# Scores before values in causal attention, and earlier normalisation in a feed-forward stage

**Trace summary.** One profiled execution on the slowest core, in us unless ns is written; L12 is line 12 of the kernel. 1 busy time (PEld: TensorE's weight loads), 2 busy tenths in 40 slices (PEclk: granted clock), 3 DMA queues, 4 the chain that ended last, 5 costly groups with the idle time before them and its releaser, 6 DMA issues.

```text
span 4339.3 us, 30638 instructions; the slowest of 8 cores (4309.5 to 4339.3 us)
## 1 busy us (share of the span) xinstructions
PE 2324.2 (54%) x8584; PEld 758.8 (17%) x8584; DVE 1265.6 (29%) x3292; ACT 839.9 (19%) x841; POOL 5.3 (0%) x31
## 2 busy tenths in 40 slices
PE   0274557445754456644556455744567445574446
PEld 0121222112211112111122112211222112221112
DVE  1333442124321144201234334222442113420104
ACT  0003100420024300244300220034001441004440
POOL 0000000000000000000000000000000000000000
PEclk9985787558855578655678668755866557775568
DMA  5310001001100011000011000100101000110000
GB/s 177 133 59 3 22 30 49 3 3 39 59 2 2 2 39 39 20 2 2 1 39 49 12 13 30 58 2 3 35 24 39 2 3 21 36 42 2 2 1 21
DMA packets 34938, 121.56 MB, mean 28 GB/s; under 512 B 4053, under 2 KB 14293, under 8 KB 28634
## 3 DMA queue, kind: packets, MB, share of 16 engines
q1 hardware_dynamic: 27866, 69.26, 4.7%
q10 hardware_dynamic: 6912, 50.33, 3.2%
HBM read 92.32 MB, written 23.07 MB: 27 GB/s over the span
## 4 chain that ended last, share of the span: by engine, by line
PE 39%; DVE 24%; ACT 14%; issue 12%; DMA 8%; DVEq 2%; ACTq 0%; SPq 0%; POOLq 0%
ACT PT L591 12%; PE PSA L680 10%; PE PSA L689 5%; PE PSA L301 4%; PE PSA L441 3%; PE PSA L487 3%; PE PSA L463 3%; DVE PT L600 3%; DMA XC<-x 2%; PE PSA L358 2%; DVE RBB L644 2%; DVE JUNK L406 2%; DVE XC L409 2%; PE PSA L363 2%; DMA out<-XC 2%
## 5 line engine op out<-in xcount | busy, mean ns | idle before, releaser
L591 ACT ACTIVATE PT<-PSA,MBCC 128x2048 bf16<-128x2048 f32 x320 | 629.7, 1968 | 882.6 <-PE PSA L689 863.2
L680 PE MATMUL PSA<-PT,VB 128*65 128x512 bf16 (+1 forms) x1024 | 433.3, 573 | 682.5 <-ACT PT L591 357.2
L301 PE MATMUL PSA<-IDE,XN 128*128 128x128 bf16 x768 | 185.2, 241 | 609.5 <-DVE XN L290 502.2
L600 DVE TENSOR_TENSOR PT<-PT,TRI 128x128 bf16<-128x128 bf16 x512 | 115.3, 225 | 1332.0 <-ACT PT L591 1289.3
L358 PE MATMUL PSA<-WS_T,XNT 128*128 128x512 bf16 x1024 | 308.0, 455 | 191.9 <-DVE XC L409 164.0
L680 PEld LDWEIGHTS PSA<-PT,VB 128*65 128x65 bf16 x1024 | 132.4, 153 | 976.6 <-issue 958.7
L363 PE MATMUL PSA<-WE_T,XNT 128*128 128x512 bf16 x1024 | 257.9, 397 | 0.0
L277 ACT ACTIVATE STAT<-STAT 128x1 f32<-128x1 f32 x96 | 19.5, 203 | 1029.1 <-DVE STAT L273 1029.1
L689 PE MATMUL PSA<-QT,KT 64*128 64x512 bf16 (+3 forms) x1024 | 215.7, 518 | 0.0
L301 PEld LDWEIGHTS PSA<-IDE,XN 128*128 128x128 bf16 x768 | 77.4, 101 | 719.9 <-issue 719.9
L621 PE MATMUL PSA<-PT,VB 128*65 128x256 bf16 (+1 forms) x256 | 52.6, 360 | 242.0 <-DVE PT L600 242.0
(11 more groups left out here) (96 smaller groups left out, 1794.7 us busy)
## 6 DMA issues: line engine op xcount, KB each, us to landing
WSTR<-wscr ACTq DMA_DIRECT2D x48, 1024.0 KB, 4.9
XC<-x SPq DMA_DIRECT2D x32, 512.0 KB
out<-XC SPq DMA_DIRECT2D x32, 512.0 KB, 2.7
wscr<-STGB SPq DMA_DIRECT2D x6, 1024.0 KB
STG<-wts SPq DMA_DIRECT2D x1, 4096.0 KB
STG<-wte SPq DMA_DIRECT2D x1, 4096.0 KB
STG<-wtp SPq DMA_DIRECT2D x1, 4096.0 KB
STG<-wtq SPq DMA_DIRECT2D x1, 4096.0 KB
```

Source lines behind the costliest of these rows:

```text
L301: last_pe = S.op("tensor", lambda e, slot=slot, dc=dc, pv=pv: e.transpose(pv, XN[:, slot, dc * 128:(dc + 1) * 128], IDE[:, :]), wait=(("s_ ...
L591: return S.op("scalar", lambda e, o=o, i=i: e.activation(o, i, AF.Exp, bias=MBCC[:, :]), wait=w, inc="s_sc")
L600: ms = S.op("vector", lambda e, sl=sl, off=off: e.tensor_mul(PT[:, sl, off:off + 128], PT[:, sl, off:off + 128], TRI[:, :]), wait=(("s_sc" ...
L680: e.matmul(PSA[0:65, ob(h) * 512 + off:(ob(h) + 1) * 512], VB[:, j, h, :], PT[:, sl, off:512], start=(j == 0), stop=(j == kend - 1))
```

**Starting point.**

| what | value |
|---|---|
| time, median of 3 runs | 4350.76 us (4342.45 to 4353.43) |
| the profiled execution's own time | 4340.93 us |
| its span, slowest core (core 5) | 4339.3 us |
| spans of the 8 cores | 4309.5 to 4339.3 us |
| PE busy | 2324.2 us (54%) |
| DVE busy | 1265.6 us (29%) |
| ACT busy | 839.9 us (19%) |
| mean granted TensorE clock | 0.686 to 0.704 |

**Reference program.**

```python
# x: (16, 2048, 1024), 16 heads of 64
x = x + 0.5 * ffn(layernorm(x))
x = x + attention(layernorm(x))
x = x + 0.5 * ffn(layernorm(x))

def attention(x):
    q, k, v = (x @ W.T + b  for each of Wq, Wk, Wv), split into 16 heads
    att = q @ k.T * 0.125, causal mask, softmax
    return (att @ v) @ Wp.T + bp

def ffn(x):
    scores = softmax(x @ W_gate)                 # 7 experts
    w = top2(scores); w = w / w.sum()
    return x @ W_shared.T + (w[0] + w[1]) * (x @ W_expert.T) + bias
```

**Modification.** In attention the fused entry `emit_pvss` (value matmuls of step jp - 1, then score matmuls of step jp) goes. Each step now emits the score matmuls of step jp (`emit_ss`), the exponential and masks, and then the value matmuls of step jp - 1 (`emit_pvv`), as TensorE entries of their own. In the feed-forward the statistics and normalisations of tiles 0, 1 and 2 are emitted ahead of the transposes of tile 0, and that of tile 3 behind the transposes of tile 1; before, tile 0 was transposed first, tile 1 normalised next, tile 2 behind the transposes of tile 1 and tile 3 behind those of tile 2.

```diff
--- before.py
+++ after.py
@@ -332,13 +332,15 @@
             evac_ms = {}
             gate_ms = {}
             mm_ms = {}
-            lnh["full"](0)
             for t in range(NT):
                 lnh["pre"](t)
             ap = {}
-            if 1 not in lnh["applied"]:
-                lnh["applied"][1] = True
-                ap[1] = lnh["apply"](1, lnh["exps"][1])
+            for t in range(3):
+                if t not in lnh["applied"]:
+                    lnh["applied"][t] = True
+                    ap[t] = lnh["apply"](t, lnh["exps"][t])
+            if 0 in ap:
+                lnh["transpose"](0, ap[0])
             for u, (t, oh) in enumerate([(t, oh) for t in range(NT) for oh in range(2)]):
                 slot = u % 2
                 bs, be = slot * 2, slot * 2 + 1
@@ -375,9 +377,9 @@
                         lnh["transpose"](t + 1, ap[t + 1])
                     else:
                         lnh["full"](t + 1)
-                    if t + 2 < NT and (t + 2) not in lnh["applied"]:
-                        lnh["applied"][t + 2] = True
-                        ap[t + 2] = lnh["apply"](t + 2, lnh["exps"][t + 2])
+                    if t == 0 and 3 not in lnh["applied"]:
+                        lnh["applied"][3] = True
+                        ap[3] = lnh["apply"](3, lnh["exps"][3])
 
                 if oh == 0:
                     gv = bank(gb, 7, (t // 2) * 8)
@@ -661,40 +663,6 @@
                 o_free_dv[h % 2] = ot
                 return ot
 
-            def emit_pvss(he, ho, jp, ee, me, mo):
-                w = [("s_sc", ee)]
-                if me:
-                    w.append(("s_dv", me))
-                if mo:
-                    w.append(("s_dv", mo))
-                if jp == 1:
-                    w.append(("s_dv", o_free_dv[0]))
-                    w.append(("s_dv", o_free_dv[1]))
-                hp = he // 2
-
-                def fn(e, he=he, ho=ho, jp=jp, hp=hp):
-                    for h in (he, ho):
-                        for j in (2 * jp - 2, 2 * jp - 1):
-                            off = off_of(j)
-                            sl = 4 * (h % 2) + (j % 4)
-                            e.matmul(PSA[0:65, ob(h) * 512 + off:(ob(h) + 1) * 512],
-                                     VB[:, j, h, :], PT[:, sl, off:512],
-                                     start=(j == 0), stop=(j == kend - 1))
-                    instr = None
-                    for h in (he, ho):
-                        hb = 64 * (h % 2)
-                        for j in (2 * jp, 2 * jp + 1):
-                            off = off_of(j)
-                            b = 2 * (h % 2) + (j % 2)
-                            instr = e.matmul(bank(b, 512 - off, off),
-                                             KT[hb:hb + 64, hp, j * 128:(j + 1) * 128],
-                                             QT[hb:hb + 64, hp, off:512],
-                                             start=True, stop=True)
-                    return instr
-                pv = S.op("tensor", fn, wait=w, inc="s_pe")
-                pt_last_pv[(jp - 1) % 2] = pv
-                return pv
-
             ot_last = 0
             for hp2 in range(HPN):
                 he, ho = 2 * hp2, 2 * hp2 + 1
@@ -710,12 +678,13 @@
                 sb_free[0] = ee
                 prev = (0, ee, ee, me, mo)
                 for jp in range(1, JP):
-                    pjp, pee, peo, pme, pmo = prev
-                    s_ms = emit_pvss(he, ho, jp, pee, pme, pmo)
+                    s_ms = emit_ss(he, ho, jp)
                     ee = emit_expb(jp, s_ms)
                     me = emit_masks(he, jp, ee)
                     mo = emit_masks(ho, jp, ee)
                     sb_free[0] = ee
+                    pjp, pee, peo, pme, pmo = prev
+                    emit_pvv(he, ho, pjp, pee, peo, pme, pmo)
                     prev = (jp, ee, ee, me, mo)
                 pjp, pee, peo, pme, pmo = prev
                 pv = emit_pvv(he, ho, pjp, pee, peo, pme, pmo)
```

**After the run.** Faster: a run takes 13.8% less time than it did.

The changed kernel takes 3731.1 us (median of 9 runs, 3726.16 to 3758.32; a tenth took 3765.42 us and is not in the median). Over the same period the kernel before took 4331.88 us (median of 10 runs); the time ratio is 0.8618, 95% interval 0.8593 to 0.8642. That is 601 us less, against a forecast of 3785 us with a range of 3700 to 3875.

A forecast was written before the change was run, and what follows sets the result against it. The prediction took attention's serial chain, with ScalarE waiting for scores, as the bound. From 4350.8 us it took 542 (waits), 8 (feed-forward) and 15 (clock gain against late value matmuls), giving about 3785 us, range 3700 to 3875.

The forecast's parts named there:

- the forecast's main term: Attention: ScalarE's 863.2 us of waiting for scores, in 256 waits, falls to 321 us; 542 us saved.
- The period: Attention, exponential to exponential: 5.24 us becomes 3.35 us at 1.2 GHz; 3.94 us becomes about 2.9 at 2.4 GHz.
- would just fit: Attention at 1.2 GHz: TensorE's work of some 3.2 us fits within the 3.35 us chain.
- The steps from the first diagonal block to the last: Attention's diagonal step: triangle masks, 1.21 us, and value matmuls, 1.68 us, leave the chain; 5.89 us become about 2.9.
- The clock: Attention: a denser TensorE may raise the granted clock, which may give 30 us more.
- the give-back: Attention, at a head's end: late value matmuls may take back 10 to 20 us.
- The feed-forward: Feed-forward: one normalisation, 0.81 us plus 0.1, leaves the chain in 16 stages; at most 15 us, 8 taken.
- The rival for a slower kernel: Attention: exponentials overlapping value matmuls' PSUM writes take 4.0 us, not 1.98; kernel about 4430 us; chance of slower 0.03.
- A hand-over between two TensorE entries: Attention: each of two TensorE hand-overs a period costs about 0.15 us.

**Why the forecast of 3785 us was right, and what it had too small.**

**The main cause: the order.** In the kernel before, a step of attention was one serial chain: exponential on ScalarE (1.98 us), value matmuls of that step, score matmuls of the next, next exponential. Since the change the scores go first, and the value matmuls, 1.89 us at 1.2 GHz, run while ScalarE works on the next exponential. ScalarE's idle time before its 320 exponentials fell from 882.6 to 308.7 us, 574 us, and the attention stages from 1797.3 to 1224.1 us, 573 us, of the 601 us in all. With the attention part alone the kernel took 3738.95 us, 593 us less than before. The order was the forecast's main term, 542 us: 863.2 us of waiting for scores in 256 waits were to become 321 us. Like for like they became 290 us; the 31 us between are about what the forecast had booked apart for the clock, 30 us.

**The period.** From one exponential to the next 3.35 us was forecast at 1.2 GHz and 2.9 at 2.4 GHz; measured were 3.41 and 2.98. The forecast said that TensorE, with 3.2 us of work a period, would just fit: it idles 0.33 us ahead of the scores at 1.2 GHz, 1.20 us at 2.4 GHz. The steps from the first diagonal block to the last were forecast at 2.9 us and take 2.83, from 6.03.

**The clock.** The mean granted clock rose from about 0.70 to 0.766, and it is tempting to credit it. The forecast gave it 30 us beyond the order, and that size holds roughly: the 144 middle steps average 3.12 us, and at 1.2 GHz throughout they would take 3.41, which is 42 us more. But it is no cause of the difference. Before, the same steps averaged 4.88 us with 5.24 at 1.2 GHz, so the clock already gave 52 us there. In the first group of a sequence the clock is 0.50 in both kernels and the stage shrank from 106 to 77 us; in the second it was 0.53 before and 0.50 after, and the stage shrank from 186 to 131 us. With the old order and four unused matmuls per step, the clock of the longest stages rose to 0.65 and 0.71, and the kernel still took 4298.76 us, only 1% less than before. In the new order a faster TensorE gains less (3.41 to 2.98 us, the 0.43 us by which the scores get shorter) than in the old (5.24 to 3.94), where the values were in the chain too.

The Trainium skill, "TensorE: Matmul & The Clock Gate", section "Part 1: The HAM clock gate", says that the half rate is the default and that activity of the array releases it. The traces agree in part: 0.75 in the long stages of the denser kernel, 0.65 and 0.71 when the old order was filled with unused matmuls. But the second group of the changed kernel, with TensorE busy for 64% of it, stayed at 0.50.

**The head's end.** The forecast let 10 to 20 us be given back where a pair of heads ends, by late value matmuls. Nothing was: last step to next head takes 7.40 us before and 7.41 after. The value matmuls of the step before the last are done under the last exponential, and the masks, last values and normalisation that follow are the same chain as before. Here the forecast was too careful.

**The sum.** The forecast saved 565 us and the kernel 601. For attention it had 542 us of waits and 30 us of clock, 572 together, and the stages shrank by 573. The 36 us that it lacked are 15 us of the give-back that did not come and some 20 us outside the attention stages, where it had only the 8 us of the feed-forward and 28 us were saved. The other 19 us between 3785 and 3731.1 are the starting value: the forecast set out from 4350.8 us, and over more runs the kernel before has a median of 4331.9. These errors all point one way, so none of them hid another: the forecast was met by its mechanism and not by luck.

Not all of the 28 us is explained. With the attention part alone the kernel saved 593 us, though its attention stages shrank by 577 us at most and its feed-forward was the old one. Some of the rest may be the lower clock in two stretches of the kernel before; this was not isolated.

**The feed-forward.** The forecast named one normalisation of 0.9 us that leaves the chain per stage and took 8 us, at most 15. The mechanism is as forecast: from the copy to the gate at the second tile it is 0.79 us instead of 1.72. The size was too small. With this part alone, the stage from its first transposed copy to its last update of XC got 1.1 us shorter in the second feed-forward and 2.1 us in the first, some 25 us in sixteen stages, and the kernel 25 us faster, 11 to 41 by the interval. In the second feed-forward the fourth copy comes 0.8 us sooner after the first (46.9 instead of 47.7 us), which is the one move that the forecast had; in the first it comes 2.3 us sooner (38.2 instead of 40.5), and why more is won there was not isolated. On top of the attention part the medians differ by only 8 us, while the stretches between the attention stages shrink from 294.8 to 291.9 us at the mean over all cores, 20 us in seven. So by the kernel's time the size of this term stays open within 8 to 25 us. The cost at the very start, where the statistics of four tiles now go first, was overlooked: the first transposed copy comes 9 us later, but the first exponential of attention only about 2 us.

**A head's first step.** In the old order a head's first transition took longer than the others at 1.2 GHz, 5.85 us at the median instead of 5.24. TensorE's values there also waited until VectorE had normalised the output of the heads before (its waits for OTMP left TensorE idle for 23.2 us between 1000 and 2000 us of the trace), and the scores stood behind them. With the two in separate entries but in the old order it was the same: 6.06 instead of 5.45. Now only the values wait, and the transition takes 3.41 us like any other. The forecast did not name this, but its 863.2 us held it: 48 times 0.6 us, 29 us that went without being asked for.

**The rival for a slower kernel.** It was that the exponential, reading PSUM, would be slowed by value matmuls that write PSUM at the same time, to 4.0 us each and 4430 us in all. It takes 1968 ns in both kernels, though 256 of the 320 now overlap such matmuls. They use different banks, 0 to 3 against 4 and 5. The Trainium skill, "PSUM — Partial Sum Buffer", section "PSUM bank collisions raise a hardware error", reports an error for two engines in the same bank and the same quarter of the partitions at once, and none for separate banks. The trace adds that separate banks cost the exponential no time.

**Splitting the fused entry.** A hand-over between two TensorE entries costs 0.21 us in the chain: in the old order with only the split, the kernel took 4423.6 us, 2.1% more. The forecast had used 0.15 us. In the new order the hand-overs lie under the exponential: the chain measures 3.41 us at 1.2 GHz with no hand-over in it. Fusing was right for the old order; what won was not the split but the order.

**What to carry to other kernels.**

When two engines hand each other work in a loop, write down one period as a chain and ask which link the next producer truly needs; what it does not need, issue behind it, so that it runs under the other engine's work. Sum the wait of the engine that paces the loop, over all its instructions and with the shapes kept apart: 863 us of waiting for scores gave the attention gain (forecast 542 us, with 30 us more by the clock; measured 573). Do not count a wait twice: the sum already holds every extra wait that stands ahead of these instructions. Program order within an engine also spreads waits: a wait that only the values needed held the scores behind them too, whether the two stood in one entry (5.85 us) or in two (6.06 us).

**What the runs showed of the hardware.**

- Filling the old order with four matmuls per step raised the clock by less than expected: 0.50 in the first stage, 0.56 in the second, 0.65 in the fourth and at most 0.71 in the eighth attention stage, the longest two, with PE busy for 67 to 70% of the longest stages. The changed kernel was granted 0.74 to 0.75 in those stages with PE busy for 58 to 59%, and 0.50 in its second group with PE busy for 64%. Busy share alone does not tell which clock a stretch is granted.
- A wait on the completion of the engine's own last entry costs TensorE 0.21 us between two groups of matmuls that otherwise follow each other (5.24 to 5.45 us a period, 5.88 to 6.09 on the diagonal), and the slower chain was also granted a lower clock (0.53 in the fourth attention stage instead of 0.56); 54 us of hand-overs came with 91 us of kernel time.
